# Softmax row sums of a cross-attention block: all sixteen heads summed on VectorE

**Profiler page.** How to read it: one execution, slowest core, us unless ns; L and a number is a source line. 1 busy time by engine, 2 the same in 40 slices (tenths; PEclk the granted TensorE clock), 3 DMA queues, 4 the chain that set the end, 5 groups by cost and what they waited for, 6 DMA issues and landing times.

```text
span 691.9 us, 10593 instructions
## 1 busy us (share of the span) xinstructions
PE 624.6 (90%) x3392; PEld 410.0 (59%) x3416; DVE 543.1 (78%) x1031; ACT 425.2 (61%) x1158; POOL 178.4 (26%) x135
## 2 busy tenths in 40 slices
PE   5667689999999999999999795999999999699996
PEld 4356566877868778687886663444444444234442
DVE  2978657788797887879876587688898988776996
ACT  3744864957759577595775844464554664399700
POOL 4653533425425254351542500000000000001000
PEclk9969999999999999999999999799999999989999
DMA  8941330031310213110114011111111013349668
GB/s 285 393 170 62 121 123 1 14 109 62 123 62 29 97 59 121 61 43 29 49 62 183 2 61 73 64 63 61 63 61 61 0 62 145 130 167 296 129 112 179
DMA packets 16657, 68.89 MB, mean 100 GB/s; under 512 B 1755, under 2 KB 2267, under 8 KB 11240
## 3 DMA queue, kind: packets, MB, share of 16 engines
q1 hardware_dynamic: 15432, 60.78, 23.7%
q0 software_dynamic: 1184, 7.61, 5.9%
HBM read 45.83 MB, written 22.55 MB: 99 GB/s over the span
## 4 chain that ended last, share of the span: by engine, by line
PE 73%; DVE 12%; ACT 6%; DMA 6%; issue 2%; SPq 1%; DVEq 0%
PE ps L1164 18%; PE ps L1386 17%; PE ps L1246 13%; PE ps L1223 8%; PE ps L1421 7%; PE ps L1237 5%; ACT pr L550 3%; DMA gu_stage<-w_gate 2%; DMA out<-x1in 2%; PE ps L1180 2%; PE ps L1411 1%; DVE kbd L759 1%; DVE wamax L726 1%; DVE hst L1053 1%; PE ps L1336 1%
## 5 line engine op out<-in xcount | busy, mean ns | idle before, releaser
L1386 PE MATMUL ps<-xqT,wguT 128*128 128x512 bf16 x687 | 155.6, 383 | 2.9 <-DVE hst L1053 1.0
L550 ACT ACTIVATE pr<-ps,nmx 128x77 f32<-128x77 f32 x512 | 136.9, 382 | 14.8 <-DVE nmx L813 12.4
L1386 PEld LDWEIGHTS ps<-xqT,wguT 128*128 128x128 bf16 x704 | 68.0, 99 | 87.2 <-DVE hs L1053 4.0
L680 ACT ACTIVATE sg<-ps,sgu_x 128x512 f32<-128x512 f32 x88 | 60.5, 688 | 78.4 <-PE ps L1386 75.8
L1246 PE MATMUL ps<-wo,oT 128*128 128x512 f32 x384 | 98.9, 403 | 5.5 <-DVE oT L837 5.2
L444 POOL TENSOR_TENSOR pr<-pr,inv 128x616 f32<-128x616 f32 x64 | 77.9, 1218 | 78.5 <-DVE inv L824 78.5
L1164 PE MATMUL ps<-xT,wq 128*128 128x512 f32 x384 | 96.9, 401 | 0.1
L1246 PEld LDWEIGHTS ps<-wo,oT 128*128 128x128 f32 x384 | 70.6, 191 | 22.3 <-DVE oT L837 8.1
L1164 PEld LDWEIGHTS ps<-xT,wq 128*128 128x128 f32 x384 | 71.1, 191 | 14.2 <-DVE xT L798 0.5
L1164 PE MATMUL ps<-kbd,qT 128*128 128x308 f32 x384 | 65.3, 317 | 8.0 <-ACT pr L550 6.2
L1421 PE MATMUL ps<-wdT,wguT 128*128 128x512 bf16 x302 | 68.3, 386 | 4.3 <-DVE wguT L1092 4.0
(11 more groups left out here) (131 smaller groups left out, 861.9 us busy)
## 6 DMA issues: line engine op xcount, KB each, us to landing
xin<-x SPq DMA_DIRECT2D x8, 1024.0 KB, 6.5
res<-x SPq DMA_DIRECT2D x8, 1024.0 KB, 4.8
out<-res SPq DMA_DIRECT2D x8, 1024.0 KB, 4.2
x1in<-out SPq DMA_DIRECT2D x8, 1024.0 KB, 4.9
out<-x1in POOLq DMA_DIRECT2D x7, 1024.0 KB, 8.0
h_dram<-hst SPq DMA_DIRECT2D x22, 256.0 KB, 2.0
hs<-h_dram SPq DMA_DIRECT2D x2, 2816.0 KB, 11.5
pr<-w_down SPq DMA_DIRECT2D x3, 704.0 KB, 13.5
```

The source lines that it names most:

```text
L550: m = act.activation(pr[:, k, h * KEYS:(h + 1) * KEYS], src, ACT.Exp, bias=nmx[:, k, h:h + 1], scale=-1.0, **sums)
L680: done(act.activation(sg[:, n % 2, :], ps[:, 2 * GU_BANK[n], :], ACT.Silu, scale=sgu_x[:, it:it + 1]), "silu")
L1386: m = pe.matmul(ps[:, 2 * GU_BANK[n] + part, :], wguT[:, k, part * I + it * P:part * I + (it + 1) * P], xqT[:, par, k, :], start=(k == 0), ...
```

**Old kernel.**

- time, median of 3 runs: 694.08 us (693.12 to 694.42)
- the profiled execution: 693.61 us, its span 691.9 us
- PE busy: 624.6 us (90%)
- DVE busy: 543.1 us (78%)
- ACT busy: 425.2 us (61%)
- POOL busy: 178.4 us (26%)
- PE in 40 slices, tenths: 5667689999999999999999795999999999699996
- DVE in 40 slices, tenths: 2978657788797787879876587688898988776996
- ACT in 40 slices, tenths: 3744864957759577595775844464554664399700

**Computes.**

```python
def _L0_xattn_ref(q, k, v, Wq, bq, Wk, bk, Wv, bv, Wo, bo):
    ...
    scale = D ** (-0.5)
    attn = jax.nn.softmax(jnp.einsum('bhqd,bhkd->bhqk', qh, kh) * scale, axis=-1)
    out = jnp.einsum('bhqk,bhkd->bhqd', attn, vh)
    out = out.transpose(0, 2, 1, 3).reshape(B, Nq, C)
    return out @ Wo.T + bo
...
x = x + _L0_xattn_ref(_layernorm(x, axis=-1), ctx_1024, ctx_1024, ...)
x = x + _L0_ffn_ref(_layernorm(x, axis=-1), ...)
return x
```

**Change tried.** ScalarE's exponentials of heads 0 to 7 lose their `accum_out`. VectorE's reduction, which ran once for each subtile (heads 8 to 15), runs twice, and stands ahead of the reciprocal of either half. It has the operation and shape that it had.

```diff
-    scores=2 * SUBS, neg_max=2 * SUBS, exps=2 * SUBS, row_sum=SUBS, inv_sum=2 * SUBS, probs=2 * SUBS,
+    scores=2 * SUBS, neg_max=2 * SUBS, exps=2 * SUBS, row_sum=2 * SUBS, inv_sum=2 * SUBS, probs=2 * SUBS,
...
                     src = ps[:, s_bank(k, hf) + h // GH % 2, (h % GH) * KEYS:(h % GH + 1) * KEYS]
-                    sums = dict(accum_out=sm[:, k, h:h + 1]) if hf == 0 else {}
                     m = act.activation(pr[:, k, h * KEYS:(h + 1) * KEYS], src, ACT.Exp, bias=nmx[:, k, h:h + 1],
-                                       scale=-1.0, **sums)
+                                       scale=-1.0)
...
             def inv_sum(t, k, hf):
                 after(dve, "exps", t, 2 * k + hf)
                 heads = slice(2 * GH * hf, 2 * GH * (hf + 1))
-                if hf:
-                    done(dve.tensor_reduce(sm[:, k, heads], pr[:, k, :].rearrange("p (h n) -> p h n", n=KEYS)[:, heads],
-                                           AX.X, ALU.add), "row_sum")
-                    after(dve, "row_sum", t, k)
+                done(dve.tensor_reduce(sm[:, k, heads], pr[:, k, :].rearrange("p (h n) -> p h n", n=KEYS)[:, heads],
+                                       AX.X, ALU.add), "row_sum")
+                after(dve, "row_sum", t, 2 * k + hf)
                 if k == 0 and hf == 0:
                     after(dve, "probs", t - 1)
                 done(dve.reciprocal(inv[:, k, heads], sm[:, k, heads]), "inv_sum")
```

**Estimate beforehand.** The prediction took TensorE to bound the six middle tiles and ScalarE to set the pace of the first and last. It summed 694.1 + 5.4 - 2 = 697.5 us, range 692.5 to 701.5, with chance 0.68 of over 0.2% slower.

**After the run.** New time over old: 1.006, so slower.

The kernel after takes 697.49 us (median of 7, 696.35 to 698.87); measured in the same sets, the kernel before takes 693.65 us. The ratio is 1.006, with a 95% interval of 1.0043 to 1.0078: 3.8 us slower. Beside the experiments further down the kernel before was run again and took a median of 693.83 us (17 runs); their ratios are taken to those runs. Ratios compare fast runs alone: one of those 17 took 956.99 us at a mean granted clock of 0.65 and is left out. The profiled execution of after has a span of 697.0 us, against 691.9 us.

A forecast was written before the change was run, and what follows sets the result against it.

The forecast's parts named there:

- the loss in the middle tiles: Six middle tiles: late probabilities idle TensorE about 0.9 us per tile, 5.4 us in all, which nothing in the second half returns.
- the relief elsewhere: First and last tiles, which follow ScalarE: without the readouts their periods shrink, about 2 us back.
- the starting time: Whole kernel before the change: 694.1 us, to which the forecast added its loss and relief.
- The main cause: Last subtile of a middle tile: the added sum between maximum and reciprocal makes GpSimd's scaled probabilities 1.13 us later in all.
- the middle term: Six middle tiles: 1.13 us later probabilities, about 0.9 us of idle TensorE per tile, 6 x 0.9 = 5.4 us.
- the delay that reaches the last maximum: Last subtile of a middle tile: one added sum of 0.80 us less 0.47 us to spare, 0.33 us of delay.
- 2 us back in the end tiles: First and last tiles: periods of 4.2 to 4.7 us shrink by 0.3 to 0.45 us, three times in each.
- counter-case: TensorE's small gaps absorb late probabilities; end tiles shorten by 8 x 0.56 = 4.5 us: 690 us; chance 0.14 of over 0.2% faster.
- A right conclusion for a wrong reason: Middle tiles: none of ScalarE's 18 us relief is on the path, since the row maximum releases each exponential group.

**Why the prediction was right, and where its terms were off.**

The prediction was 697.5 us, slower, and the measured time was 697.49 us. The direction and the mechanism of the loss in the middle tiles were right. That the number was met to 0.01 us is luck: the loss in the middle tiles was put 0.9 us too high, the relief elsewhere 1.3 us too high, and the starting time 0.45 us too high (694.1 us against 693.65 us), and these cancel.

- **The main cause, as predicted.** A tile is four subtiles of 128 rows, and its second half opens with TensorE's transposes of the scaled probabilities. In the last subtile the added sum, VectorE's new reduction over heads 0 to 7, stands between the last row maximum and the reciprocal that releases GpSimd, and nothing covers it. GpSimd's probabilities came 0.94 us late (22.34 us after the tile's first scores instead of 21.40), and the transposes waited for them; TensorE idled 0.53 us where it had no such wait before. Each middle tile grew from 42.93 to 43.68 us. With only the last subtile's sum put back on ScalarE, and VectorE's other 24 added sums kept, the period was 42.95 us and the kernel took 694.14 us, at a ratio of 0.9996 to the kernel before. With only that sum on VectorE, four of five periods were 43.54 to 43.59 us. That kernel took 698.67 us, but 1.8 us of it in the profiled execution was a single stop of ScalarE that no semaphore explains.
- **The size of the middle term.** The prediction had 1.13 us of delay, 0.9 us of idle TensorE, and 5.4 us for six tiles. The delay was 0.94 us, the growth of a tile 0.76 us, and 6 x 0.76 = 4.5 us. The part taken too high was the delay that reaches the last maximum through the sum ahead of it: 0.17 us, not 0.33. That sum added 0.82 us, but the step from a maximum to the next sum shrank by more than the idle 0.47 us in it, from 1.22 to 0.69 us, and two other steps by 0.06 us each. In the middle tiles the x residual did not hold up the q projections, which ended 21.86 us into the tile in both kernels.
- **The step that failed: 2 us back in the end tiles.** The prediction said that steps of 4.2 to 4.7 us from scores to scores would shrink by 0.3 to 0.45 us three times in the first tile and three times in the last. In the first tile the two later steps were 4.69 and 4.68 us against 4.67 before, because VectorE's added sum entered the loop from the copy of x to the next maximum; only the first step shrank, from 5.51 to 4.78 us. The first q projection then waited 0.98 us for the last x residual and ran longer at the lower clock: 5.49 us, where it took 4.08 us before. In the last tile one step of three shrank, from 4.19 to 3.87 us. In the profiled pair the first tile lost about 1.5 us. The last gained 1.27 us up to its transposes and lost 1.21 us behind them. The medians leave 3.8 - 4.5 = -0.7 us for everything outside the middle tiles. The start of the kernel alone, 75.04 us in one trace and 73.88 us in the other, differs by more, so this is no sign of relief in the end tiles.
- **What the readouts were worth.** As its counter-case the prediction had both end tiles shorter by the full readouts, 4.5 us, and the kernel at 690 us. With the first eight heads' sums left out on both engines the kernel took 689.89 us, 4 us under the kernel before, with the middle period unchanged at 42.93 us. Of the 4.6 us between the profiled executions, 2.7 us lay in the end tiles and 1.9 us in stretches that hold no softmax, so 4 us is not the worth of the readouts alone. In the first tile the scores took 14.42 us with no sums for these heads, 15.43 us with VectorE's and 16.13 us with ScalarE's: VectorE's sums took more than half of that gain back.
- **A right conclusion for a wrong reason.** The prediction said that nothing of ScalarE's relief is on the path in the middle tiles, because each group of exponentials starts when its row maximum releases it. The conclusion is true against the kernel before, whose TensorE waited for no exponential between 139 and 354 us. The reason is not: of the 40 groups in that stretch only 5 waited for the maximum before, 7.5 us in all, and 34 did after, 22.4 us in all. The relief turned into idle time of ScalarE. The conclusion does not hold either once VectorE has the extra sums: with both engines summing the kernel took 707.78 us and the period was 44.93 us, for in four middle tiles the weight loads of the transposes of x then waited 0.87 to 0.96 us for slow exponentials. The relief of ScalarE is what kept the loss at 3.8 us.

The Trainium skill, page "VectorE: DVE Perf Modes", section "Rules for kernel authors", says to expect no faster mode of `tensor_reduce` and calls it the slowest of VectorE's operations. No run here shows anything of the modes. The trace does not bear out the second point: a sum over 616 float32 values in each partition took 0.79 us, 1.3 ns for each value, and VectorE's subtraction over 512 values 0.67 to 0.69 us, as much for each. The Trainium skill, page "Perfetto Trace Analysis", section "Optimization Strategies", says to speed up the engines for which the matmul engine sits idle; the traces bear this out, for in the middle tiles TensorE waited for no exponential, and leaving the sums of eight heads out altogether kept the period at 42.93 us.

**What to carry to other kernels.**

When work moves from a busy engine to a less busy one, ask of every instance what it stands in front of: of the four moved sums of a saturated tile three cost 0.02 us by themselves, and the fourth 0.61 to 0.66 us, because only it stood between the last input and the step that TensorE takes next; all four cost 0.76 us. Look for this at the turn from one half of a tile to the next, where the pipelining that hides latency ends. A mixed split, with the exposed instance left on the old engine, is the natural form. Here it only returned to the old time (0.9976 to 1.0015), since the relief of ScalarE had nothing to give in the middle tiles.

**What was not expected of the hardware.**

TensorE's granted clock in the end tiles moved with small changes of timing, and by more than the terms that were being weighed. These are stretches of 2 us of the kernel before, from 390 to 396 us, then of the kernel after, from 394 to 400 us (PE, PEld, DVE, ACT, POOL busy; PEclk; DMA share; GB/s):

```profile
390.00:392.00 2.00, 1.05 (x7) 1.05 (x8) 1.07 (x3) 2.00 (x14) 0.70 (x1) 1.00 0.00 0
392.00:394.00 2.00, 2.00 (x7) 1.51 (x6) 1.00 (x2) 2.00 (x15) 1.55 (x2) 0.51 0.03 8
394.00:396.00 2.00, 2.00 (x7) 1.59 (x6) 0.85 (x2) 1.08 (x6) 0.88 (x1) 0.64 0.00 0
```

```profile
394.00:396.00 2.00, 0.66 (x4) 0.67 (x5) 1.66 (x4) 2.00 (x11) 1.22 (x1) 1.00 0.00 0
396.00:398.00 2.00, 2.00 (x12) 1.69 (x11) 1.82 (x4) 1.69 (x9) 1.22 (x1) 1.00 0.04 8
398.00:400.00 2.00, 1.63 (x10) 1.09 (x9) 1.00 (x2) 1.16 (x6) 1.22 (x1) 1.00 0.00 0
...
420.00:425.00 5.00, 4.23 (x11) 3.12 (x12) 3.70 (x10) 0.27 (x1) 0.00 (x0) 0.66 0.00 0
```

A granted clock of 1.00 is the level of 2.4 GHz and 0.50 that of 1.2 GHz. Before, TensorE waited 1.91 and then 2.22 us for exponentials, after which the clock fell and twelve products of the output projection took 4.49 us; after, it waited 1.91 us twice, the clock stayed, and the same twelve took 2.92 us. The kernel after met the lower clock later, from 420 us on, where 30 such products took 8.76 us; before, the same 30 lay between 417.38 and 425.05 us, 7.67 us with a short wait among them. The Trainium skill, page "TensorE: Matmul & The Clock Gate", section "What's actually happening", has the clock go down when the engine has been idle and names the same two levels. The trace agrees with both, with a clock of 0.51 behind the two waits.

This exchange repeated in the six traces: the three kernels without readouts in the last tile's first three subtiles kept 1.00 through its first half, and the three with them did not. Two of the first three met the lower clock at the end of the tile (8.76 and 8.75 us). One profile of each kernel is too little for a rule.

Two observations stay without a shown cause. The twelve times with the last subtile's sum put back fall into two groups, four from 690.39 to 691.42 us with a mean granted clock of 0.968 to 0.970, and eight from 693.64 to 695.69 us with 0.959 to 0.967. So the clock goes with the time; what sets it from run to run is open. The first scores began at 73.88 and 73.95 us in the two kernels without any readout and at 75.04 to 75.60 us in the four with them; six traces are too few to tie the one to the other. GpSimd's multiplication took 1.218 us before and after, so VectorE's extra sums did not slow it.
